# Casting the found neighbour indices on ScalarE instead of VectorE in a fused two-layer kernel

## What was changed

VectorE no longer casts. The last search step of each tile counts up `idx_up` instead of `tk`. ScalarE casts both tiles of a half with one instruction of 128x64, after its sums and ahead of its copies of keys and indices, once the turned indices of the half before are out of the way (`idxT_ps`). It counts up a new semaphore, `idxf_up`, on which TensorE's turn waits. ScalarE's copies of keys no longer have a wait of their own for the search, as the cast ahead of them has it.

```diff
+        idxf_up = sem("idxf_up")
...
                         ins = dve.max_index(idx[:, i, eight], val[:, i, eight], key[:, i, :])
-                    ins.then_inc(tk, 1)
-
-            def search_end(b, half):
-                dve.wait_ge(idxT_ps, b * 2 + (half + 1))
-                for n, i in enumerate((2 * half, 2 * half + 1)):
-                    dve.wait_ge(tk, 21 + n)
-                    dve.tensor_copy(idxf[:, i, :], idx[:, i, :]).then_inc(idx_up, 1)
+                    ins.then_inc(tk if k < STEPS - 1 else idx_up, 1)
...
-                    search_end(t, half)                      # first_layer's loop
...
-                if k1 == STEPS:
-                    search_end(LAG, half)                    # first_search
...
-                        if first == NG // 2 - 1:
-                            search_end(g + (slot + LAG), half)   # two_batches of VectorE
...
+            def float_idx(b, half):
+                act.wait_ge(idx_up, b * 4 + (2 * half + 2))
+                act.wait_ge(idxT_ps, b * 2 + (half + 1))
+                act.activation(idxf[:, 2 * half:2 * half + 2, :], idx[:, 2 * half:2 * half + 2, :], ACT.Copy).then_inc(idxf_up, 1)
...
             def next_keys(b, half):
                 for i in (2 * half, 2 * half + 1):
-                    act.wait_ge(idx_up, b * 4 + (i + 1))
                     act.wait_ge(key_ps, b * 4 + (i + 5))
...
+                    float_idx(t, half)                       # first_layer of ScalarE
                     next_keys(t, half)
                     copy_idx(t, half)
...
             def bring(b, half, keys):
+                float_idx(b, half)
                 if keys:
                     next_keys(b, half)
                 copy_idx(b, half)
...
             def turn_idx(b, half):
-                pe.wait_ge(idx_up, b * 4 + (2 * half + 2))
+                pe.wait_ge(idxf_up, b * 2 + (half + 1))
```

## What the kernel has to compute

```python
def bknn(x, k):
    inner = 2.0 * jnp.einsum('bcn,bcm->bnm', x, x)
    sq = jnp.sum(x * x, axis=1)
    pairwise = sq[:, None, :] - inner + sq[:, :, None]
    _, idx = jax.lax.top_k(-pairwise, k)
    return idx
idx = bknn(xyz[:, 0:2, :], K)                     # K = 32, N = 512
g = jnp.take_along_axis(feat, idx.reshape(B, N * K)[:, None, :], axis=2)
g = jnp.transpose(g.reshape(B, F, K, N), (0, 3, 2, 1))
x = jnp.einsum('bnkf,gf->bnkg', g, W) + b
...                                               # normalised over all of it
x = jax.nn.relu(gamma[None, :, None] * xn + beta[None, :, None])
return jnp.max(x.reshape(B, F, N, K), axis=-1)

x = x + _L0_xattn_ref(_layernorm(x), ctx_4096, ...)      # quantised matmul with the context
x = x + _L0_attn_ref(...); x = x + _L0_ffn_ref(...)
x = x + _L1_xattn_ref(ctx_4096, _layernorm(x), ...)      # the lookup above
x = x + _L1_attn_ref(...); x = x + _L1_ffn_ref(...)
```

## Where the time went without the edit

| | |
|---|---|
| time before, median of 3 | 893.45 us (891.24 to 896.01) |
| the profiled execution, its time and its span | 884.5 us, 882.8 us |
| VectorE (DVE) busy | 819.1 us, 93% of the span |
| ScalarE (ACT) busy | 685.6 us, 78% |
| TensorE (PE) busy | 638.9 us, 72% |
| GpSimd (POOL) busy | 517.4 us, 59% |
| VectorE busy from 500 to 720 us (middle stage) | 219.80 of 220.00 us |
| ScalarE busy in the same 220 us | 195.85 us |
| TensorE busy in the same 220 us, granted clock | 162.61 us, 0.90 |
| VectorE busy from 38 to 170 us (first stage) | 126.95 of 132.00 us |
| casts of the indices on VectorE, L649 | 64; 153 ns shortest, 181 ns median, 1943 ns longest |

### One profiled run, no edit

The page is one execution under the profiler, slowest core; times in us unless marked ns, Lnnn a source line. Parts: engine busy times, 40 slices in busy tenths (PEclk is TensorE's granted clock), DMA queues, the critical chain, the costliest instruction groups (busy, mean ns, idle before and its releaser), DMA issues.

```text
span 882.8 us, 20619 instructions
## 1 busy us (share of the span) xinstructions
PE 638.9 (72%) x7375; PEld 272.1 (31%) x7375; DVE 819.1 (93%) x1704; ACT 685.6 (78%) x937; POOL 517.4 (59%) x281
## 2 busy tenths in 40 slices
PE   1566677777687767777777876777877677878578
PEld 0222223645433322223232222332333233323233
DVE  7989999998859989999999999999999999999763
ACT  3899984424699979989897989898998968777621
POOL 2000024012299779878886888888788868787400
PEclk9987668858599889989998889999899889999879
DMA  6345460004132240404042332404042335240001
GB/s 231 87 141 191 145 197 15 2 2 191 53 149 99 101 195 7 198 1 197 26 171 76 125 118 82 193 4 197 1 197 75 125 156 204 108 195 0 21 4 48
DMA packets 20040, 95.47 MB, mean 108 GB/s; under 512 B 7573, under 2 KB 12705, under 8 KB 15882
## 3 DMA queue, kind: packets, MB, share of 16 engines
q1 hardware_dynamic: 19978, 94.59, 28.1%
HBM read 90.13 MB, written 2.88 MB: 105 GB/s over the span
## 4 chain that ended last, share of the span: by engine, by line
DVE 57%; issue 15%; PE 13%; ACT 10%; DVEq 2%; DMA 2%; SPq 1%; ACTq 0%
DVE idx L642 12%; DVE val L637 11%; DVE hot L819 10%; DVE left L639 9%; DVE xnT L824 6%; PE psG L1367 5%; ACT hot L1039 4%; PE psG L1399 3%; ACT junk L1075 3%; DVE idxf L649 1%; DMA pts_dram<-hot 1%; DVE st L587 1%; SPq L326 1%; ACT spread L919 1%; DVE spread L689 1%
## 5 line engine op out<-in xcount | busy, mean ns | idle before, releaser
L537 POOL TENSOR_SCALAR hot<-spread,stepb 128x2048 uint8<-128x2048 f16 x232 | 485.1, 2108 | 122.0 <-PE psG L1367 106.1
L1367 PE MATMUL psG<-hot,fcur 128*32 128x512 bf16 x6144 | 397.5, 411 | 124.9 <-DVE hot L819 96.0
L1039 ACT ACTIVATE hot<-spread,stepb 128x2048 uint8<-128x2048 f16 x168 | 330.9, 2002 | 0.0
L1367 PEld LDWEIGHTS psG<-hot,fcur 128*32 128x32 bf16 x6144 | 161.2, 103 | 355.5 <-DVE hot L819 115.0
L1075 ACT ACTIVATE junk<-psG,offset 128x512 bf16<-128x512 f32 x256 | 173.1, 684 | 67.7 <-PE psG L1367 67.7
L642 DVE FIND_INDEX8 idx<-val,key 128x8 uint32<-128x512 f32 x256 | 170.3, 681 | 0.0
L819 DVE TENSOR_SCALAR hot<-spread,pos 128x2048 bf16<-128x2048 f16 x112 | 161.3, 1462 | 0.1
L637 DVE MAX8 val<-left 128x8 f32<-128x512 f32 x192 | 122.3, 676 | 0.0
L824 DVE TENSOR_REDUCE xnT<-psG 128x512 f32 (+1 forms) x128 | 86.6, 676 | 21.5 <-ACT junk L1075 20.7
L639 DVE MATCH_REPLACE8 left<-val,left 128x512 f32<-128x512 f32 x128 | 85.3, 672 | 0.0
L1139 PE MATMUL psK<-pts 4*128 4x512 f32 x128 | 69.5, 665 | 18.3 <-DMA pts<-pts_dram 18.3
(11 more groups left out here) (246 smaller groups left out, 529.2 us busy)
## 6 DMA issues: line engine op xcount, KB each, us to landing
spread<-idx_dram SPq DMA_DIRECT2D x16, 4096.0 KB, 12.0
spread<-in_ctx SPq DMA_DIRECT2D x16, 1024.0 KB, 4.8
fcur<-feat SPq DMA_DIRECT2D x16, 96.0 KB, 13.1
x<-in_x SPq DMA_DIRECT2D x1, 1024.0 KB, 5.4
hot<-in_L_attn_Wo SPq DMA_DIRECT2D x1, 1024.0 KB
hot<-in_L_attn_mask SPq DMA_DIRECT2D x1, 1024.0 KB, 5.5
hot<-in_L_attn_weight SPq DMA_DIRECT2D x1, 1024.0 KB, 9.0
key<-max_dram SPq DMA_DIRECT2D x16, 64.0 KB, 2.1
```

The lines of the kernel that those rows point to most:

```text
L537: pool.tensor_scalar(low_bytes(i % 2, m), spread[:, slot, RG * D * i:RG * D * (i + 1)], SAT, stepb[:, m:m + 1], ALU.mult, ALU.add).then_in ...
L1039: act.activation(low_bytes(i % 2, m), spread[:, slot, RG * D * i:RG * D * (i + 1)], ACT.Identity, bias=stepb[:, m:m + 1], scale=SAT).then_ ...
L1367: mm = pe.matmul(psG[F * j:F * j + F, i % 4, :], fcur[:, slot, part, m, :], hot[:, i % 2, m, D * j:D * j + D], start=(part == 0 and m == O ...
```

## Forecast, written ahead of the run

The prediction took VectorE to pace the first and middle stages, with ScalarE and TensorE keeping most of the middle's gain. From 893.45 us it took 5 us (middle) and 3 us (first stage), giving 885.5 us, range 870 to 895.

## Timing with the edit

The kernel now needs 2.0% more time.

| | before | after |
|---|---|---|
| time, median of 4 runs each | 893.16 us (891.24 to 896.01) | 911.51 us (906.76 to 916.15) |
| ratio, 95% interval | | 1.0203 (1.0124 to 1.0281) |
| the profiled execution, its time and span | 884.5, 882.8 us | 916.03, 914.3 us |
| VectorE busy, 500 to 720 us | 219.80 us | 193.91 us |
| ScalarE busy, 500 to 720 us | 195.85 us | 185.67 us |

The change made the kernel slower. VectorE did get its time back: of 220 us it is now idle for 26.

A forecast was written before the change was run, and what follows sets the result against it.

The forecast's parts named there:

- VectorE is saturated in the middle stage: Middle stage, about 330 to 720 us: VectorE never idle, casts hold the chain 1.36 us per half; alone, 30 us over 22 halves.
- ScalarE and TensorE keep most of it: Middle stage: of the 30 us possible if VectorE alone set the pace, these two engines leave only 5 us.
- the period becomes 20.1 us: Middle stage: the turn and everything behind it come 0.24 us earlier, halves shorten from about 20.3 us; 22 halves give 5 us.
- The first stage gives 3 us: First stage: VectorE paces it, with casts of 0.30 us and about 0.1 us handover per half; eight halves give 3 us.
- The strongest way to the other side: Middle stage: longer TensorE stand before the turn, group behind at 5.5 not 4.1 us, about 916 us; slower given 0.13.
- The opposite: Middle stage: the group of 48 matmuls behind the turn runs in 2.77 us, ending near 860 us; no chance of its own.

## Looking back

### Why the prediction was wrong

The forecast was 885.5 us, faster, with 870 to 895 as its range; the time was 911.51 us against 893.16, ratio 1.0203 (1.0124 to 1.0281). The main cause: the cast went to a place in ScalarE's list behind two sums, so that TensorE's turn of the indices waits for those sums in every half (a half is the search of half a batch; the middle stage has 23 between its first and last turn). TensorE stands 3.28 us ahead of the turn instead of 1.25 or nothing, the group of matmuls behind it then runs for the most part at the lower level of the clock, 4.5 to 5.3 us instead of 2.8 to 4.5 for 48 matmuls in most halves, and ScalarE waits for that group. An ordinary half takes 20.48 us instead of 19.52 on average. Two runs show it. With the casts left on VectorE and only the turn made to wait for these sums, the ordinary halves took 20.48 us and the kernel 902.78 us against 890.39. With 12 unused matmuls put into the stand of the changed kernel, and the turn still behind the sums, the granted clock was 0.99, the ordinary halves took 18.3 us and the kernel 872.46 us: the tie costs by way of the clock. With the cast on ScalarE moved ahead of the sums, the kernel took 858.27 us against 889.39.

- *VectorE is saturated in the middle stage, and the casts cost it 1.36 us in a half.* Right for the half that was read and for most; in others the two casts took 0.3 or 0.6 us. VectorE's busy time fell from 219.80 to 193.91 us between 500 and 720 us. Where the cast was taken off it and put ahead of ScalarE's sums, the ordinary half became 18.8 us, so in that place the move is worth about 0.75 us a half.
- *ScalarE and TensorE keep most of it.* Right, and more than that: they kept all. When VectorE did its two casts in addition to ScalarE's one, into a tile that nobody reads, the kernel took 911.42 us, as the change alone does.
- *ScalarE's sums end at 577.50, a cast of 0.25 us follows, the turn comes at 577.80 instead of 578.04, and everything behind it moves by 0.24 us; the period becomes 20.1 us.* This is the step that failed, in two places. The cast took 0.27 us, and from the end of the sums to the turn it took 0.28 us instead of 0.54, the gain that was forecast. But what stands behind the turn did not move with it: from the start of the group behind the turn to ScalarE's next sum it took 4.92 us instead of 4.34, as the clock was lower, a loss of 0.58 us (4.34 is the half that was read, 4.92 a neighbouring one of the kernel after). And the 20.3 us of the half that was read was taken for the length of all of them. Against 20.3 the new 20.48 is only 0.2 us more; the rest of the loss is that ten of 21 ordinary halves had taken 17.9 to 19.2 us. In five of them the turn ran 2.0 to 3.1 us before ScalarE's sums ended, in four it came behind them but with no stand of TensorE, and in six of these nine the group behind it ran in 2.77 us. With the turn tied to the sums TensorE stands 3.28 us every time and no such half is left within the stage. It is 23 x 0.96 = 22 us of the 28.5 us by which the middle is longer in the two profiled executions (28.5 of 31.5 us; the medians differ by 18.35).
- *The first stage gives 3 us, since VectorE paces it.* It gave nothing. Up to ScalarE's eighth copy of turned indices the kernel before took 150.69 us, and three kernels with the first stage of the changed one took 150.8 to 151.1; the changed one itself took 152.50 us, and two kernels with the first stage of the one before 150.73 and 153.26. VectorE's busy time there fell by 4.6 us and became idle time.
- *The strongest way to the other side: TensorE stands longer ahead of the turn and the group behind runs at the lower clock, 916 us.* This is what happened, with the chance of 0.13 for slower that it had been given. Its reason was half wrong. VectorE's blocks coming earlier do not matter (the kernel with VectorE's two idle casts has the same stand of 3.28 us); the place of the cast does. Its size was not right either: the group behind the turn was to take 5.5 us instead of 4.1, a net loss of 1.16 us in every half; it took mostly 4.5 to 4.9, and the 0.96 us that a half lost on average came for the larger part from the fast halves, which this rival did not know of. That 916 us is near the profiled 916.03 is therefore luck in part. The opposite, a group at 2.77 us, was to end near 860 us; with the stand filled it ran in 2.77 us and the changed kernel took 872.46, with four long halves in it.
- The rest of the loss, about 6 us, lies in halves of 24 to 26 us, three after and two before. In each of them TensorE stands 3.6 to 5 us at the jump back of its loop, with no semaphore that it waits for. The queue that brings instructions tells the turns of the loop with such a stand from those without. In the kernel before it moved 9 packets from 470 to 545 us, where the loop turned with a stand, and none from 545 to 636 us, where it turned without. The whole program had 45 packets with two such turns (the kernel before), 54 with three (after), 63 or 64 with four, and 27 with none (the cast ahead of the sums): 9 for each. In the seven profiles the loop jumps back 28 times; 19 jumps have these packets and a stand of 3.1 to 5.2 us, 9 have neither. It reads as if TensorE waits there for instructions that are brought again; no run tested that. Why in some turns and not in others, and how many such turns the executions without a profile had, stays open. The pages of the kernel before, after, and with the early cast:

```profile
q8 instruction: 45, 0.74, 0.4%
...
q8 instruction: 54, 0.88, 0.4%
...
q8 instruction: 27, 0.44, 0.2%
```

The Trainium skill, in "TensorE: Matmul & The Clock Gate", section "HAM oscillation — how this bites in real kernels", describes a kernel in which every piece of work is followed by a wait (there for a DMA) that lets the clock drop, so that each next piece starts at the low level. The traces here agree in kind: in the stretches behind the turn the granted clock was 0.58 behind a stand of 3.28 us, 0.66 behind 1.25 us, and 1.00 with no stand. It is not so in every half: with the cast ahead of the sums the stand was 1.95 us, and 2 of 23 groups behind it still ran in 2.77 us.

### What to carry to other kernels

When a small operation moves to another engine, ask for its place in that engine's list as much as for the engine's spare time: its consumer now waits for everything ahead of it. Here 0.27 us of work behind 1.3 us of sums made the kernel 2% slower, and ahead of them 3% faster (about a third of the latter by long halves that happened to be absent). Ask as well what clock the consumer has after the new wait. Before one half of a loop is taken for all, list the lengths of all; if some are clearly faster, ask what frees them and whether the change ties it.

### What the runs showed of the hardware

Filling TensorE's stands with matmuls of no use took 39 us off a kernel of 911 us, where ScalarE and TensorE form the ring; in the kernel before, where VectorE sets the pace too, 5 such matmuls took nothing off (890.67 against 889.39 us).

The two 128x32 casts cost VectorE 0.30 us together while GpSimd was idle, and 1.36 us while it made its blocks. VectorE's and then GpSimd's timeline before:

```profile
374.93 1.36 DVE L649 CAST idxf<-idx 128x32 f32<-128x32 uint32 x2
```

```profile
369.86 6.31 POOL L537 TENSOR_SCALAR hot<-spread,stepb 128x2048 uint8<-128x2048 f16 x3
```

GpSimd's run of blocks ends at 376.17, and the chain of waits has the second cast from 376.12. "SBUF — State Buffer", section "SBUF: two separate sides", of the Trainium skill says that GpSimd and a VectorE instruction in a two-port mode share one pair of ports, which whoever starts first holds for its whole instruction. The trace of the kernel before agrees in all 23 halves from 265 us on. In 21 of them a GpSimd block had begun before the first cast, and the cast ended 0.03 to 0.04 us after that block, whether it thereby took 0.55 or 1.94 us. In the other two the cast began first, at 414.01 and 656.20 us, the block at 414.06 and 656.29, and the cast took 0.15 us. No run took GpSimd away. ScalarE's cast took 0.27 us beside a busy GpSimd (0.24 to 0.28 us over all 32).
